# Writing the inputs of nine state scans to two PSUM banks instead of the state buffers

### What does this kernel compute?

```python
delta = jax.nn.softplus(delta_r @ W_dt + b_dt)
A = -jnp.exp(A_log)
deltaA = jnp.exp(delta[..., None] * A)              # the factors
dBu = delta[..., None] * Bm[:, :, None, :] * u[..., None]   # the inputs

def step(h, inp):
    dA_t, dBu_t, C_t = inp
    h = dA_t * h + dBu_t
    y_t = jnp.einsum('bdn,bn->bd', h, C_t)
    return (h, y_t)
```

### What does the change do?

The first nine inputs are written to PSUM banks 4 (`SUMS`) and 7 (`SMALL`) by turns, and their scans read them from there. The first input waits until bank 4's shares have been read, an input waits for the scan two states back, which is the last user of its bank, and the wait for a state buffer moves from the input to the scan. On TensorE the mean of the second half (bank 7) and the first gathering (bank 4) wait until the nine scans are done.

```diff
-    B_ROWS, INPUTS, GROUP = (2, 3), (0, 5), 4
+    B_ROWS, GROUP = (2, 3), 4
+    INPUTS_BESIDE, INPUTS_AFTER = (SUMS, SMALL), (0, 5)
...
         if i:
             pe.wait_ge(self.z_ready, i)
+            pe.wait_ge(self.state_ready, AFTER)
         self.norm.mean(pe, i)
...
         if n == 0 and i == 0:
-            pe.wait_ge(self.share_kept, 2 * SUBS)
+            pe.wait_ge(self.state_ready, AFTER)
...
         if n == 0:
             dve.wait_ge(self.du_ready, i + 1)
-        if s >= STATE_BUFFERS:
-            dve.wait_ge(self.weighed_ready, s - STATE_BUFFERS + 1)
-        dve.tensor_tensor(self.state[s % STATE_BUFFERS], self.delta_u[i],
+            dve.wait_ge(self.share_kept, 2 * SUBS)
+        if s >= 2:
+            dve.wait_ge(self.state_ready, s - 1)
+        dve.tensor_tensor(self.input_bank(s).rearrange("p (c t) -> p c t", c=IC), self.delta_u[i],
                           self.rows[i][:, n // 2, 0, n % 2:n % 2 + 1, :].broadcast_to([P, IC, P]),
                           ALU.mult).then_inc(self.input_ready, 1)

     def input_bank(self, s):
-        return self.ps[:, self.INPUTS[s % 2], :]
+        return self.ps[:, (self.INPUTS_BESIDE if s < AFTER else self.INPUTS_AFTER)[s % 2], :]
...
         state = self.state[s % STATE_BUFFERS].rearrange("p a b -> p (a b)")
-        given = state
-        if s >= AFTER:
-            given = self.input_bank(s)
+        if s >= STATE_BUFFERS:
             dve.wait_ge(self.weighed_ready, s - STATE_BUFFERS + 1)
-        dve.tensor_tensor_scan(state, self.factor[s % FACTORS].rearrange("p a b -> p (a b)"), given, 0.0, ALU.mult,
-                               ALU.add).then_inc(self.state_ready, 1)
+        dve.tensor_tensor_scan(state, self.factor[s % FACTORS].rearrange("p a b -> p (a b)"),
+                               self.input_bank(s), 0.0, ALU.mult, ALU.add).then_inc(self.state_ready, 1)
```

### What did one profiled run look like?

How to read it: one execution, slowest core, us unless ns; L and a number is a source line. 1 busy time by engine, 2 the same in 40 slices (tenths; PEclk the granted TensorE clock), 3 DMA queues, 4 the chain that set the end, 5 groups by cost and what they waited for, 6 DMA issues and landing times.

```text
span 306.8 us, 5538 instructions; the slowest of 8 cores (303.4 to 306.8 us)
## 1 busy us (share of the span) xinstructions
PE 248.4 (81%) x2182; PEld 202.4 (66%) x2182; DVE 199.8 (65%) x407; ACT 154.2 (50%) x365; POOL 80.0 (26%) x93
## 2 busy tenths in 40 slices
PE   5989957845970589999999999995967889977692
PEld 3868746744850567888999999984967535644151
DVE  0023999999599934415518034769995997999921
ACT  1014877563359024444454135459751665949503
POOL 0010388400000000005404131233652324455500
PEclk9999969795697599999999999999597999999889
DMA  7999998100000000007800000051000005300000
GB/s 161 353 304 335 326 290 301 50 0 2 2 1 0 2 4 2 2 0 198 354 2 1 2 2 0 2 202 74 2 0 0 3 0 114 163 0 2 17 0 17
DMA packets 6889, 25.24 MB, mean 82 GB/s; under 512 B 896, under 2 KB 1856, under 8 KB 5968
## 3 DMA queue, kind: packets, MB, share of 16 engines
q1 hardware_dynamic: 6864, 24.90, 25.4%
HBM read 24.60 MB, written 0.29 MB: 81 GB/s over the span
## 4 chain that ended last, share of the span: by engine, by line
PE 22%; DVE 13%; issue 9%; POOL 5%; ACT 4%; DMA 1%; ACTq 0%; POOLq 0%; DVEq 0%; SPq 0%
PE ps_layers L1012 6%; PE ps_layers L1000 5%; POOL scratch L1465 5%; DVE scratch L1425 3%; DVE scratch L1359 3%; PE ps_layers L986 2%; DVE scratch L1398 2%; PE ps_layers L1230 2%; ACT scratch L1339 1%; PE ps_layers L970 1%; DVE scratch L1102 1%; DMA w_down_early<-b_c 1%; PE ps_layers L118 1%; DVE scratch L1093 1%; PE ps_layers L1210 1%
## 5 line engine op out<-in xcount | busy, mean ns | idle before, releaser
L1339 ACT ACTIVATE scratch<-scratch 128x124 f32<-128x124 f32 x128 | 38.1, 389 | 7.4 <-DVE scratch L1425 4.9
L1230 PE MATMUL ps_layers<-scratch,const 128*128 128x512 f32 x64 | 31.7, 619 | 3.6 <-POOL scratch L1465 3.6
L1119 POOL TENSOR_TENSOR scratch<-scratch 128x512 f32<-128x512 f32 x16 | 20.6, 1308 | 47.5 <-DVE scratch L1093 44.0
L678 DVE SCALAR_TENSOR_TENSOR scratch<-scratch,vec 128x256 f32<-128x256 f32 x72 | 30.2, 482 | 3.4 <-ACT scratch L541 2.9
L1425 DVE TENSOR_TENSOR_SCAN scratch<-scratch,ps_layers 128x512 f32<-128x512 f32 x23 | 27.7, 1212 | 0.0
L1465 POOL TENSOR_TENSOR scratch<-scratch,w_up_early 128x512 f32<-128x512 f32 x16 | 19.0, 1191 | 29.4 <-DVE scratch L1425 27.2
L1012 PE MATMUL ps_layers<-scratch 128*128 128x128 f32 x128 | 19.1, 313 | 7.8 <-DVE scratch L1102 7.8
L392 PE MATMUL ps_layers<-scratch 128*128 128x256 f32 x96 | 25.2, 420 | 0.1
L363 POOL TENSOR_SCALAR scratch<-scratch 128x1 f32<-128x1 f32 (+30 forms) x31 | 19.4, 627 | 15.8 <-ACT scratch L597 13.0
L1012 PEld LDWEIGHTS ps_layers<-scratch 128*128 128x128 f32 x128 | 17.9, 224 | 8.4 <-DVE scratch L1102 8.4
L392 PEld LDWEIGHTS ps_layers<-scratch 128*128 128x128 f32 x96 | 20.2, 217 | 3.7 <-issue 0.5
(11 more groups left out here) (202 smaller groups left out, 531.1 us busy)
## 6 DMA issues: line engine op xcount, KB each, us to landing
scratch<-in_Wkqv SPq DMA_DIRECT2D x1, 3072.0 KB, 18.3
scratch<-in_x_and_W SPq DMA_DIRECT2D x4, 512.0 KB, 8.3
w_up_early<-in_W_up SPq DMA_DIRECT2D x4, 512.0 KB, 20.1
w_down_early<-in_W_down SPq DMA_DIRECT2D x4, 512.0 KB, 23.2
scratch<-in_W_up SPq DMA_DIRECT2D x4, 512.0 KB, 8.9
scratch<-in_W_down SPq DMA_DIRECT2D x4, 512.0 KB, 9.8
scratch<-in_Wg SPq DMA_DIRECT2D x1, 1024.0 KB, 20.2
scratch<-in_Wo SPq DMA_DIRECT2D x1, 1024.0 KB, 23.0
```

Of the source, the lines that this page charges most:

```text
L678: dve.scalar_tensor_tensor(own, padded[n % 2][:, kind * SEQ:(kind + 1) * SEQ, j:j + L], tap_weight(kind, n, j), own, ALU.mult, ALU.add).th ...
L1119: pool.tensor_tensor(self.gated[s % GATED], self.gated[s % GATED], self.shares_sb[i][:, e:e + 1].broadcast_to([P, FC, P]), ALU.mult).then_ ...
L1230: pe.matmul(self.ps[:, self.SUMS, :], self.mem.cst["ident"], self.weighed[(i * STATES + n) % Y_BUFFERS].rearrange("p a b -> p (a b)"), sta ...
L1339: a = act.activation(out[:, c, :, 1:L], self.delta[i].rearrange("p c (q l) -> p c q l", l=L)[:, c, :, 1:L], ACT.Exp, scale=self.neg_a[:, w ...
```

### How fast was the old version?

| | |
|---|---|
| time, median of 3 runs | 308.55 us (307.43 to 310.11) |
| the profiled execution, time / span of its slowest core | 308.62 / 306.8 us |
| spans of the 8 cores | 303.4 to 306.8 us |
| VectorE busy over the span | 199.8 us (65%) |
| 204 to 232 us: busy VectorE / TensorE / ScalarE / GpSimd | 27.54 / 19.85 / 20.15 / 14.78 us of 28 |
| 204 to 232 us: granted TensorE clock | 0.87 |
| 262 to 307 us: busy VectorE / GpSimd | 32.39 / 16.54 us of 45 |

### What was expected?

VectorE was taken to bound the second pass over the experts: 5.2 us off nine scans, 4.7 us of it on the path, less 0.5 us of waits, net about 4.2 us, giving 304.2 us, range 302.2 to 306.2.

### Did it help?

The edit saved 0.59% of the run time.

Over 22 runs of each, taken in turns, the changed kernel takes 0.9941 of the time of the kernel before (95% interval 0.9912 to 0.997): 0.6% or about 1.8 us less, where about 4.3 us less was forecast. A second comparison, six runs against seven, gave 0.9843 (0.9764 to 0.9923). The sign is the forecast one, and the size lies between 0.3% and 2.4%; the traces are far sharper than the times, so what follows goes by them.

What follows compares the result with a forecast made beforehand.

Steps and rivals of the forecast that it cites:

- VectorE bounds the second pass over the experts: Second pass over the experts, 204 to 232 us: everything waits for VectorE, busy 27.54 of 28 us.
- The nine scans would fall to 1.21 us each: Nine scans of the second pass: a PSUM input frees them from GpSimd's products; 16.1 to 10.9 us, 4.7 us on the path.
- The inputs themselves cost the same: State inputs ahead of the nine scans: writing them to PSUM leaves their length alone, 0.67 against 0.70 us.
- The waits cost 0.5 us: Four inputs directly behind a scan: each now waits for its end, 1.25 us after its start, not 1.13; 0.5 us added.
- The rest would move up with it: Everything behind the second pass starts from the last down projection, so it should all move up by about 4.2 us.
- small plus: Last down projection, 3.56 us after a gap: shorter gaps might keep the clock up; possible extra gain, no size given.
- The rival, that TensorE or ScalarE would become the limit of the stretch: Second pass: VectorE waits for TensorE or ScalarE's factors, gain under 1 us, at 308 us; 0.15 for within 1%.

### Why was the prediction right in its direction and wrong in its size?

The main cause, outright: in the stretch that the change touches, VectorE got 4.7 us from its scans and gave 2.55 us back, 1.84 us of it because the inputs of states 2 and 8 now start 0.02 to 0.03 us behind GpSimd's product and wait for it, 1.62 us instead of 0.70. 4.2 us less was forecast for this stretch, and 2.15 us less was measured. With one wait moved off these two inputs the stretch from the first of the nine scans to the last expert product was 18.35 us, with such a wait put on two more inputs 22.32 us; it is 20.35 us in the changed kernel and 22.49 before.

- **VectorE bounds the second pass over the experts: right.** The residual behind it came earlier by all that its stretch lost, or more, in the six cores read of the changed kernel (cores 2 to 7): by 2.15 to 3.2 us, measured against seven of the eight cores before.
- **The nine scans would fall to 1.21 us each, 5.2 us in sum, 4.7 us of it ahead of the last expert product: right.** They sum to 10.9 us in the changed kernel, 16.1 before. With GpSimd's weighing of the nine states cut to one column in each chunk, the scans of the kernel before take 1.21 us as well, so the cause is the one that was given.
- **"The inputs themselves cost the same": wrong, and this is the step that failed.** The input multiplies two tensors from SBUF as the old scan did, and is as exposed to GpSimd. The four inputs directly behind a scan were first before, since they started ahead of the scan's recorded end. The prediction priced their later start at its own length and did not ask who would then be first. The trace before held the sign: the inputs of states 4 and 7 started behind GpSimd's product and took 1.22 us, not 0.67. Now the inputs of states 2 and 8 start behind it too and take 1.62 us. The Trainium skill states both halves, on the page "SBUF — State Buffer", section "Who interferes with whom": a VectorE instruction with two SBUF inputs contends with a GpSimd instruction that reads SBUF, one with at most one SBUF input, outside the 2-port modes, doesn't, and "Issue order, not op shape, decides who blocks." The trace agrees on each: the scans with one input in PSUM take 1.19 to 1.22 us, all 32, with GpSimd at work beside them; an input takes 1.62 us where it starts 0.03 us behind GpSimd and 0.70 us where it starts 0.04 us ahead.
- **The waits cost 0.5 us: nearly.** They are 0.11 us each on the inputs of states 3 and 6 and 0.19 us each on those of 2 and 8, 0.6 us. The numbers close: 4.70 less 1.84 less 0.60 is 2.26 us, and 2.15 were measured. The 0.1 us that is left lies in the four inputs that wait for a scan: without a collision they take 0.70 us and not 0.67, and that is not the price of PSUM, as behind such a wait they take 0.69 us into SBUF. With only the waits put into the kernel before, the stretch grew by 0.77 us, to 23.26.
- **The rest would move up with it: right, and no more than that.** From the residual to the last scan it is 56.6 us in seven cores before and in six read after. The "small plus" for the clock came in part: from the last expert product to the residual, over the last down projection, it is 3.94 us in the mean and was 4.53. It would not have been small: five matmuls of idle data, put where TensorE waits 2.7 to 3.6 us for the last expert product, took that to 2.80 us and the stretch from residual to last scan to 54.25 us, in all eight cores, 3.5 us together, and the median core's span from 300.3 to 296.4 us. So the granted clock in this place was a bigger term than the one that failed, and the change brought only 0.6 us of it in the mean.
- **The time.** A core gained 2.15 to 3.2 us in its traced stretches, and the median of the eight cores' spans shows that: 303.1 and 303.4 us in two sets of executions of the kernel before, 301.1 and 300.3 us in the two sets of the changed one, 2.0 to 3.1 us less. The time is that of the slowest core. It stood 3.2 us above the median core in the first comparison of the changed kernel and 1.3 us in the second, against 2.5 us before, and so 1.8 us less (0.9 to 2.7) was measured in the one and 4.8 us less (2.4 to 7.3) in the other. In the changed kernel's trace cores 2 to 7 reach their first scan between 201.8 and 206.7 us, ahead of everything that the change touches. What sets the distance of the slowest core from the others was not settled.
- **The rival, that TensorE or ScalarE would become the limit of the stretch: did not happen.** From the first scan to the last expert product it is 20.35 us in all cores, at whatever clock, and VectorE is busy nearly all the time: in core 2 for 21.22 of the 21.5 us from 202 to 223.5.

### What carries over to other kernels?

When one input of a VectorE operation moves to PSUM, look at its neighbours too: those that still read two SBUF operands inherit the race with GpSimd, and a wait of 0.1 us can decide it. Look for a neighbour that already takes longer in some places (1.22 us beside 0.67 here). Put waits that are met anyway (for loads) on an instruction that has no rival just then, not on the one that is released by the same scan as GpSimd. And where TensorE idles 2.7 to 3.6 us ahead of a product on the critical chain, price the clock behind it, and not only the idle time.

### What did the runs show of the hardware that was not expected?

- GpSimd starts 0.07 or 0.08 us behind the recorded end of the scan that releases it. VectorE's next input starts 0.08 us ahead of that end where it does not wait for this scan, also where it has one or two other waits that have long been met, as the inputs of states 2 and 8 of the kernel before. Where it waits for the scan, it starts 0.03 us behind the end, and with a wait for a load in front of that, long met, 0.10 or 0.11 us behind. This extra wait flips the order between the engines. A met wait that stood behind the wait for the scan did not: with the new waits alone put into the kernel before, the input of state 6 started 0.03 us behind.
- Two waits that had long been met, put on two more inputs of the changed kernel, made its stretch 1.97 us longer (20.35 to 22.32 us, and the ratio went from 0.9941 or 0.9843 to 1.0001); moving two others by one input made it 2.0 us shorter (to 18.35 us, ratio 0.9787).
- After 2.7 to 3.6 us without work TensorE comes back at a granted clock that differs by core: from the last expert product to the residual it was 0.77 in core 2 of the changed kernel (2.7 us idle ahead), 0.71 in core 7 and 0.50 in core 5 (3.6 us in both), and 0.50 in cores 2 and 4 of the kernel before (3.4 us). Where it stays at 0.5, which is the lower of its levels, 1.2 of 2.4 GHz, the 4.51 us from residual to scan stand against 3.29 us at 1.00. The Trainium skill ("TensorE: Matmul & The Clock Gate", section "What's actually happening") has it that only these two levels exist and that activity releases the lower one; a window of these traces can show a mean between them, as the 0.77 does, and no figure here speaks against it.
- The clock behind this gap settled on one side or the other by core: residual to last scan was 54.2 to 54.5 us in seven of eight cores with the two waits moved (18.35 us from the first scan to the last expert product), in none of the six that were read of the changed kernel, in five of eight with GpSimd's weighing cut (17.49 us), in three of eight with two more waits (22.32 us) and in one of eight before (22.49 us). Whether a shorter stretch ahead makes the higher level likelier was not tried, and these counts do not settle it.
